# The last tile's ones counted by VectorE, and the last transposes interleaved

### What does this kernel compute?

```python
embs = [jnp.dot(x, w) for x, w in zip(xs, ws)]
emb_sum = embs[0]
q_emb = jnp.dot(xs[0] ** 2, ws[0] ** 2)
for i in range(1, len(xs)):
    emb_sum = emb_sum + embs[i]
    q_emb = q_emb + jnp.dot(xs[i] ** 2, ws[i] ** 2)
fm_ans = 0.5 * (emb_sum ** 2 - q_emb)
return jnp.concatenate([fm_ans] + embs, axis=-1)
```

### Which lines change?

For the very last tile VectorE counts the ones with the same instruction as for all tiles before (`count_ones`, into one more column of `one_counts`), where GpSimd wrote a mask and TensorE multiplied it. GpSimd keeps the mask of the tile before it. On TensorE the last transposes are put in another order: first half of the totals, first half of the last sums, second half of the totals, second half of the sums.

```diff
--- before.py
+++ after.py
@@ -222,7 +222,7 @@
         is_set = [sb(f"is_set{i}", [P, CHUNK * BATCH], F32R) for i in range(SETS)]
         is_one = [sb(f"is_one{i}", [P, LOAD * BATCH], U8) for i in range(2)]
 
-        one_counts = sb("one_counts", [P, NCOUNTS], F32)
+        one_counts = sb("one_counts", [P, NCOUNTS + 1], F32)
         set_counts = sb("set_counts", [P, NCHUNKS + 1], F32)
 
         one_sum = sb("one_sum", [P, 1], F32)
@@ -523,15 +523,13 @@
                     else:
                         nc.gpsimd.tensor_copy(total[:, :], turned[n % 2][:, :]).then_inc(added, 1)
             weigh()
-            for half in range(2):
-
-                for load in FINAL.loads[2 * half:2 * half + 2]:
-                    pool.wait_ge(x_landed[load.land], 16 * (load.turn + 1))
-
-                pool.wait_ge(ones_counted, NCOUNTS - 1)
-                nc.gpsimd.tensor_scalar(last_ones[:, half * BATCH:(half + 1) * BATCH],
-                                        in_ring(FINAL.at + half * BATCH, BATCH), 1.0, None, ALU.is_equal
-                                        ).then_inc(masked, 1)
+
+            for load in FINAL.loads[:2]:
+                pool.wait_ge(x_landed[load.land], 16 * (load.turn + 1))
+
+            pool.wait_ge(ones_counted, NCOUNTS - 1)
+            nc.gpsimd.tensor_scalar(last_ones[:, 0:BATCH], in_ring(FINAL.at, BATCH), 1.0, None, ALU.is_equal
+                                    ).then_inc(masked, 1)
 
 
         @block.tensor
@@ -589,21 +587,20 @@
                         turn(n, slice(0, NB)).then_inc(sums_turned, 1)
 
             n = NT - 1
+            pe.wait_ge(emb_copied, n - 1)
             for half, blocks in enumerate(halves):
                 pe.wait_ge(added, n + half + 1)
                 for b in range(blocks.start, blocks.stop):
                     last = nc.tensor.transpose(turned_total[:, b, :, :], total[:, b * P:(b + 1) * P],
                                                identity[:, :])
                 last.then_inc(total_turned, 1)
-            pe.wait_ge(emb_copied, n - 1)
-            for half, blocks in enumerate(halves):
                 pe.wait_ge(sums_copied, n + half + 1)
                 last = turn(n, blocks)
             last.then_inc(sums_turned, 1)
 
             flag = sums[0:1, summing(NT - 2, 0), :]
-            for i in range(4):
-                pe.wait_ge(masked, i // 2 + 1)
+            pe.wait_ge(masked, 1)
+            for i in range(2):
                 nc.tensor.matmul(flag, minus_ones[:, :], last_ones[:, i * HALF:(i + 1) * HALF], start=i == 0,
                                  stop=False, skip_group_check=True)
             pe.wait_ge(sums_counted, 4)
@@ -641,12 +638,11 @@
             nc.vector.memset(set_counts[:, :], 0.0).then_inc(constants, 1)
             dve.wait_ge(constants, 8)
 
-            def count_ones(at, length, c):
+            def count_ones(at, length, c, to=0):
                 if c >= 2:
-
                     dve.wait_ge(ones_counted, c - 1)
                 nc.vector.tensor_scalar(
-                    is_one[c % 2][:, 0:length], in_ring(at, length), 1.0, None, ALU.is_equal, ALU.add,
+                    is_one[c % 2][:, to:to + length], in_ring(at, length), 1.0, None, ALU.is_equal, ALU.add,
                     accum_out=one_counts[:, c:c + 1]).then_inc(ones_counted, 1)
 
 
@@ -657,7 +653,10 @@
                 for load in count.loads:
                     dve.wait_ge(x_landed[load.land], 16 * (load.turn + 1))
                 count_ones(count.at, count.length, count.c)
-
+            for load in FINAL.loads[2:]:
+                dve.wait_ge(x_landed[load.land], 16 * (load.turn + 1))
+
+            count_ones(FINAL.at + BATCH, BATCH, NCOUNTS, 2 * BATCH)
 
             n = NT - 1
             dve.wait_ge(total_weighted, 1)
@@ -671,7 +670,7 @@
                                                scalar=weight[:, 0:1], in1=total[:, at], op0=ALU.mult,
                                                op1=ALU.add).then_inc(added, 1)
                 if half == 0:
-                    dve.wait_ge(ones_counted, NCOUNTS)
+                    dve.wait_ge(ones_counted, NCOUNTS + 1)
                     nc.vector.tensor_reduce(one_sum[:, :], one_counts[:, :], mybir.AxisListType.X, ALU.add
                                             ).then_inc(sums_counted, 1)
             dve.wait_ge(set_counted, NCHUNKS + 1)
```

### Where does the old version spend its time?

One profiled execution on the slowest core, in us unless ns is written; L12 is line 12 of the kernel. 1 busy time (PEld: TensorE's weight loads), 2 busy tenths in 40 slices (PEclk: granted clock), 3 DMA queues, 4 the chain that ended last, 5 costly groups with the idle time before them and its releaser, 6 DMA issues.

```text
span 276.5 us, 2773 instructions
## 1 busy us (share of the span) xinstructions
PE 219.0 (79%) x894; PEld 154.3 (56%) x894; DVE 222.7 (81%) x144; ACT 226.3 (82%) x284; POOL 117.5 (42%) x83
## 2 busy tenths in 40 slices
PE   0449978699998867968886887887688788689995
PEld 0327746477776555646664654654555565566752
DVE  3677967887798888878978978977987987999873
ACT  0758799899998788989868868867877877899984
POOL 0446665866324109347324134134044041083925
PEclk9995899999999999999999999999999999999999
DMA  6999999999999999999999999999999999999996
GB/s 247 424 406 425 410 433 422 418 430 428 419 423 424 430 415 409 432 428 419 429 421 432 421 427 427 425 421 423 422 428 433 424 413 424 409 417 408 406 399 230
DMA packets 17391, 113.93 MB, mean 412 GB/s; under 512 B 3168, under 2 KB 4448, under 8 KB 11232
## 3 DMA queue, kind: packets, MB, share of 16 engines
q1 hardware_dynamic: 11952, 106.96, 92.5%
q10 hardware_dynamic: 5424, 6.79, 6.8%
HBM read 110.85 MB, written 2.88 MB: 411 GB/s over the span
## 4 chain that ended last, share of the span: by engine, by line
DMA 66%; issue 14%; ACT 11%; PE 5%; ACTq 1%; POOLq 1%; POOL 1%; DVE 0%; SPq 0%
DMA x_ring<-in_x_dram 57%; DMA whole<-in_w_dram 9%; ACT is_set L414 8%; PE sums L552 4%; ACT whole L406 1%; POOLq L209 1%; PE sums L569 1%; POOL is_one L532 1%; ACT turned L425 1%; ACTq L393 1%; ACT results L430 0%; ACTq L401 0%; DVE is_one L648 0%; ACTq L400 0%; ACT turned L474 0%
## 5 line engine op out<-in xcount | busy, mean ns | idle before, releaser
L648 DVE TENSOR_SCALAR_CACHE_REDUCE is_one<-x_ring 128x4096 uint8<-128x4096 f32 (+2 forms) x64 | 218.9, 3436 | 46.2 <-DMA x_ring<-in_x_dram 44.7
L414 ACT ACTIVATE is_set<-x_ring 128x2048 fp32r<-128x2048 uint32 (+2 forms) x112 | 191.1, 1709 | 31.4 <-DMA x_ring<-in_x_dram 31.3
L552 PE MATMUL sums<-is_set,low 128*128 128x512 f32 x396 | 135.1, 423 | 54.2 <-ACT is_set L414 48.5
L552 PE MATMUL sums<-is_set,high 128*128 128x512 f32 x396 | 127.6, 404 | 0.0
L552 PEld LDWEIGHTS sums<-is_set,low 128*128 128x128 f32 x396 | 69.6, 193 | 93.9 <-issue 41.7
L508 POOL CAST high<-whole 128x1024 fp32r<-128x1024 f32 (+5 forms) x31 | 27.1, 874 | 141.9 <-ACT whole L406 141.9
L552 PEld LDWEIGHTS sums<-is_set,high 128*128 128x128 f32 x396 | 76.6, 193 | 18.7
L510 POOL TENSOR_TENSOR low<-whole,high 128x1024 fp32r<-128x1024 f32 (+5 forms) x31 | 60.7, 1960 | 2.5
L414 ACT ACTIVATION_READ_ACCUMULATOR is_set<-x_ring 128x1 f32 x112 | 21.1, 188 | 0.0
L406 ACT ACTIVATE whole<-whole 128x512 f32<-128x512 f32 (+5 forms) x31 | 16.6, 535 | 5.2 <-DMA whole<-in_w_dram 5.2
L521 POOL TENSOR_TENSOR total<-total,turned 128x1024 f32<-128x1024 f32 x8 | 19.2, 2402 | 0.0
(11 more groups left out here) (38 smaller groups left out, 14.8 us busy)
## 6 DMA issues: line engine op xcount, KB each, us to landing
x_ring<-in_x_dram SPq DMA_DIRECT2D x39, 2048.0 KB, 20.8
x_ring<-in_x_dram SPq DMA_DIRECT2D x20, 512.0 KB, 17.9
x_ring<-in_x_dram SPq DMA_DIRECT2D x6, 1024.0 KB, 21.2
whole<-in_w_dram ACTq DMA_DIRECT2D x19, 256.0 KB, 9.9
x_ring<-in_x_dram SPq DMA_DIRECT2D x3, 1536.0 KB, 21.7
out_dram<-results SPq DMA_DIRECT2D x9, 256.0 KB, 9.1
x_ring<-in_x_dram SPq DMA_DIRECT2D x4, 256.0 KB, 14.0
whole<-in_w_dram ACTq DMA_DIRECT2D x2, 192.0 KB, 6.5
```

Of the source, the lines that this page charges most:

```text
L414: nc.scalar.activation(is_set[chunk.k % SETS][:, 0:length], in_ring(chunk.place, length).bitcast(U32), ACT.Sign, accum_out=set_counts[:, c ...
L552: last = nc.tensor.matmul(sums[:, summing(n, half), :], w, x[:, at:at + HALF], start=first, stop=False, skip_group_check=True)
L648: nc.vector.tensor_scalar(is_one[c % 2][:, 0:length], in_ring(at, length), 1.0, None, ALU.is_equal, ALU.add, accum_out=one_counts[:, c:c + ...
```

### How long did it take before?

| | |
|---|---|
| timed runs | 278.21, 278.0, 277.96 us |
| span of the profiled execution | 276.5 us |
| DMA of x and w | 113.93 MB, mean 412 GB/s |
| TensorE busy | 219.0 us (79%) |
| VectorE busy | 222.7 us (81%) |
| ScalarE busy | 226.3 us (82%) |
| GpSimd busy | 117.5 us (42%) |

### Faster or slower?

New time over old: 0.9982, so close to no change.

| | before | after |
|---|---|---|
| median | 278.04 us (19 runs) | 277.59 us (19 runs) |
| ratio, 95% interval | | 0.9982 [0.9976, 0.9989] |
| span of the profiled execution | 276.5 us | 275.9 us |

The medians lie 0.45 us apart, 0.16%. The ratio of the table gives 0.18%, with an interval of 0.11 to 0.24%, which is 0.31 to 0.67 us: the kernel is faster, by less than 0.2% most likely, though the interval reaches past that. One of the 19 executions of the kernel before took 299.17 us, where the others took at most 278.25 us; it is left out of the ratio and doesn't move the median.

What follows compares the result with a forecast made beforehand. The input stream was taken to bound the kernel almost to the end, then the flag chain behind GpSimd's second mask. Of 0.44 us gained on the flag, 0.3 us was kept because of the stores: 277.7 us, range 277.3 to 278.1 us.

Steps and rivals of the forecast that it cites:

- The main cause: Behind the input stream: the flag chain ends last, held by GpSimd's second mask until 273.08 us; the change removes that mask.
- Step 1: ScalarE's tail: its embedding copy and store issue, until 273.40 us, become the limit; flag sum starts there, 0.44 us earlier.
- Step 2: VectorE's tail: the added 1.22 us count delays the first addition to the totals about 0.2 us, mostly caught up again.
- Step 3: TensorE's last transposes: the new order saves about 0.3 us; the embedding copy stays within 0.1 us of its place.
- Step 4: Program's end: the embedding's store lands at 275.1 us, so stores may end last; 0.3 us of the 0.44 us kept.
- The limit that the prediction feared: Program's end: with the flag earlier, stores may end last, the embedding's landing 0.35 us behind the flag's present end.

### Why was the prediction right?

The prediction was 277.7 us (277.3 to 278.1), most likely within 0.2%; the kernel took 277.59 us.

**The main cause.** The kernel before ended with its flag, the number that says whether the two counts disagree, and the flag waited for GpSimd's second mask. The change took this wait away: the flag ends 6.68 us behind the start of the first mask instead of 7.19 us, and the time fell from 278.04 to 277.59 us. With the move of the count to VectorE alone the kernel took 277.74 us (6.82 us to the flag); with the new order of the transposes alone 278.02 us (7.19 us). With the whole change and the second mask still made, but read by nobody, it took 277.58 us. So it was the wait for the mask and not GpSimd's work beside the others.

Two of TensorE's matmuls went together with the wait, and no run keeps them without it. By an estimate they were no limit of their own: in the kernel before, the pair ahead of the wait starts at 272.30 us, and what follows such a pair starts 0.43 us behind it (272.04 and 272.47 us in the kernel after). So without the wait the second pair would have started at 272.73 us instead of 273.13 us, and the flag sum at 273.44 us, no later than ScalarE's own order allowed. The pair, in the timeline of the kernel before:

```profile
272.30 0.59 PE L607 MATMUL sums<-is_one,minus_ones 128*1 128x512 bf16 x2
```

**Step 1, ScalarE's own order becomes the next limit: right, a little small.** The prediction let the flag sum start when ScalarE had copied the embedding and issued its store, 0.44 us earlier. It started there (copy at 272.14 us, issue at 272.77 us, flag sum at 273.18 us), 0.51 us earlier measured from the mask's start: the copy came 0.11 us earlier, and 0.04 us pass between the end of the issue and the flag sum.

**Step 2, the added count delays the first addition by about 0.2 us and most is caught up: right, a little large.** The addition started 269.16 - 267.41 = 1.75 us behind the first mask, against 269.20 - 267.56 = 1.64 us before: 0.11 us. The second started 270.10 - 267.41 = 2.69 us behind it, against 2.71 us before, where it waited for the last matmuls.

**Step 3, the order of the transposes saves TensorE about 0.3 us: right in kind, too large.** With the count alone the embedding copy stands at 272.32 - 267.45 = 4.87 us and with both parts at 272.14 - 267.41 = 4.73 us, against 4.84 us before. The order is worth 0.14 us on the copy: TensorE's last transposes are 0.25 us shorter, but start 0.11 us later, because they wait for ScalarE's copy of the second half. The prediction put the copy within 0.1 us of its old place, and it came 0.11 us earlier. That is near in part by luck, since a delay and a saving that were both put too large stood against each other. The order counts only together with the count, because then the flag sum stands behind the copy.

**Step 4, the stores take 0.14 us of the gain: the term that was mis-sized.** The prediction set the landing of the embedding's store at 275.1 us against the end of the flag at 274.75 us, and concluded that the stores might soon end last. It left out what follows the flag. SyncE reads it in steps of 0.68 us, which puts even SyncE's side at 275.5 us: the landing was 0.4 us ahead of it, not 0.35 us behind. And the end hangs on VectorE, which reads the flag too and waits for no store; it closes 0.1 to 0.2 us behind SyncE before and after. In the kernel after, SyncE does wait about 0.1 us for the landing, but the end keeps its distance from the flag (1.75 us before, 1.81 us after, within the rounding of the spans). So the trace shows nothing lost to the stores. The medians give 0.45 us for the flag's 0.51 us, and the interval of 0.31 to 0.67 us can't tell the two apart. The forecast was 0.3 us because the flag's gain (0.44 for 0.51 us) and the loss to the stores (0.14 us for none) were off to the same side.

**The limit that the prediction feared does exist, 0.1 us further on.** With the last store issued by SyncE, the flag ended another 0.44 us earlier, the store landed about 0.1 us later, the time stayed at 277.68 us, and SyncE, its branch waiting 0.4 us for the landing, closed 0.2 us behind VectorE. There the load of the flag was also slower, 830 ns on VectorE. With that store left out as well, load and landing both gave way, and the kernel took 277.18 us. With the kernel after changed only to make its flag 0.50 us later, it took 278.04 us. So a later flag costs its full delay, within what the medians resolve, and an earlier flag alone should bring about 0.1 us (an estimate from SyncE's and VectorE's closing rows) before the landing takes over.

All kernels in one table; the time less the distance to the flag is constant within 0.11 us wherever the flag sets the end:

| kernel | time, us | mask start to flag end, us | difference |
|---|---|---|---|
| before | 278.04 | 7.19 | 270.85 |
| order of transposes alone | 278.02 | 7.19 | 270.83 |
| after, flag made later | 278.04 | 7.18 | 270.86 |
| count alone | 277.74 | 6.82 | 270.92 |
| after | 277.59 | 6.68 | 270.91 |
| after, mask made but unread | 277.58 | 6.66 | 270.92 |
| store by SyncE, left out | 277.18 | 6.24 | 270.94 |
| store by SyncE | 277.68 | 6.24 | 271.44 |

### What carries over to other kernels?

When several chains join at a program's end, follow each engine's to its last row, with every load and register step in between; a comparison at the last busy row was wrong here, because the slowest reader of the flag, VectorE, wasn't in it. For differences of tenths of a microsecond, measure the tail from a common event (the landing of the last input but one, here) and not from the start of the trace: 0.15 us of the 0.66 us between these two traces was the stream's. Here the work on an idle engine was free until someone waited for it, and then only the wait counted.

### What did the runs show of the hardware?

- A mask of 128x1024 fp32, written as bf16, took GpSimd 2.78 us, where VectorE counted as much, accumulation and all, in 1.22 us. The Trainium skill (GPSIMD Engine Reference, section Engine selection) calls GpSimd's elementwise operations of one input "roughly line-rate"; this trace doesn't bear that out for this compare, 2.3 times VectorE's time, and the measurement decides.
- SyncE's load of one number from SBUF into a register (`TENSOR_LOAD`) took 468 ns, and 678 ns with the steps behind it; VectorE's load took 542 ns. The Trainium skill (DMA: Bandwidth & Descriptors, section Latency and other measured facts) gives `tensor_load` a floor of about 600 ns; the trace shows less.
- With the last store issued by SyncE these loads took 727 ns on SyncE and 830 ns on VectorE, and 467 and 540 ns when the store was left out. The load of the kernel after, which also ran while the store's data moved, took 468 ns, so traffic beside it isn't enough as a reason. What makes the load longer stays open.
- Two ScalarE copies of 1x512 from PSUM, each 0.59 and 0.57 us long in its row, started 0.50 us apart: the first added 0.09 us less than its row shows.
